# A state-space stage: half the output bias added to the state in place, the doubling moved into the sum

**Profile.** One profiled execution on the slowest core, in us unless ns is written; L12 is line 12 of the kernel. 1 busy time (PEld: TensorE's weight loads), 2 busy tenths in 40 slices (PEclk: granted clock), 3 DMA queues, 4 the chain that ended last, 5 costly groups with the idle time before them and its releaser, 6 DMA issues. The chain is left out here.

```text
span 2089.2 us, 39471 instructions
## 1 busy us (share of the span) xinstructions
PE 1803.3 (86%) x14845; PEld 1603.2 (77%) x14940; DVE 1194.7 (57%) x2534; ACT 990.4 (47%) x1957; POOL 432.5 (21%) x666
## 2 busy tenths in 40 slices
PE   2699999957999999477768858859999999999998
PEld 1577777746878887255568858859999999999998
DVE  2566776635676766488746658843454444444443
ACT  1367767642555555455555545533343333333431
POOL 3534433011111110244338900000000000000000
PEclk9799999978999999699979989979999999999999
DMA  5866666518877773630000033130000000000000
GB/s 162 174 123 132 133 137 129 94 42 183 174 161 162 156 155 63 208 102 1 0 1 1 1 119 120 60 115 6 10 10 20 10 10 10 20 10 10 10 15 11
DMA packets 107275, 159.95 MB, mean 77 GB/s; under 512 B 13424, under 2 KB 85872, under 8 KB 103152
## 3 DMA queue, kind: packets, MB, share of 16 engines
q1 hardware_dynamic: 102032, 154.14, 30.4%
q10 hardware_dynamic: 5120, 4.20, 1.1%
HBM read 107.97 MB, written 49.81 MB: 76 GB/s over the span
## 5 line engine op out<-in xcount | busy, mean ns | idle before, releaser
L2112 ACT ACTIVATE ffn_slots<-ps,ffn_sh 128x256 f32<-128x256 f32 x256 | 107.6, 472 | 320.9 <-PE ps L2018 320.6
L2018 PE MATMUL ps<-ffn_uT_hi,h 128*128 128x256 f32 x1024 | 243.9, 282 | 2.5 <-DVE ffn_uT_lo L2172 2.5
L2018 PE MATMUL ps<-ffn_gT_lo,ffn_h 128*128 128x256 f32 x1024 | 243.8, 281 | 0.0
L2018 PE MATMUL ps<-ffn_uT_lo,h 128*128 128x256 f32 x1024 | 243.7, 281 | 0.0
L2018 PE MATMUL ps<-ffn_gT_hi,ffn_h 128*128 128x256 f32 x1024 | 243.7, 281 | 0.0
L2018 PEld LDWEIGHTS ps<-ffn_uT_hi,h 128*128 128x128 f32 x1024 | 192.7, 188 | 2.7 <-DVE ffn_uT_lo L2172 2.7
L2018 PEld LDWEIGHTS ps<-ffn_gT_hi,ffn_h 128*128 128x128 f32 x1024 | 192.7, 188 | 0.0
L2018 PEld LDWEIGHTS ps<-ffn_gT_lo,ffn_h 128*128 128x128 f32 x1024 | 192.7, 188 | 0.0
L2018 PEld LDWEIGHTS ps<-ffn_uT_lo,h 128*128 128x128 f32 x1024 | 192.7, 188 | 0.0
L218 POOL TENSOR_TENSOR shifted<-moments,eps 128x2 f32<-128x2 f32 (+1 forms) x24 | 9.7, 405 | 847.7 <-DVE moments L189 847.7
L679 ACT ACTIVATE cross_probs<-ps 128x512 f32<-128x512 f32 x192 | 115.4, 602 | 108.3 <-PE ps L489 70.5
(11 more groups left out here) (425 smaller groups left out, 5332.8 us busy)
## 6 DMA issues: line engine op xcount, KB each, us to landing
latent_split<-latent_qk_hi SPq DMA_DIRECT2D x16, 512.0 KB, 3.3
latent_split<-latent_qk_lo SPq DMA_DIRECT2D x16, 512.0 KB, 4.2
queries<-latent_split SPq DMA_DIRECT2D x32, 256.0 KB, 5.0
keys<-latent_split SPq DMA_DIRECT2D x32, 256.0 KB, 6.5
cross_split<-cross_qk_hi SPq DMA_DIRECT2D x16, 512.0 KB, 3.2
cross_split<-cross_qk_lo SPq DMA_DIRECT2D x16, 512.0 KB, 4.5
queries<-cross_split SPq DMA_DIRECT2D x32, 256.0 KB, 5.2
keys<-cross_split SPq DMA_DIRECT2D x32, 256.0 KB, 6.7
```

Of the source, the lines that this page charges most:

```text
L2018: last = nc.tensor.matmul(out_ap, a, b, start=start and n == 0, stop=stop and n == 1, **kw)
L2112: last = nc.scalar.activation(slots[:, p % 2, a], halved(HIDDEN_BANK + p % 2)[:, a, :], ACT.Gelu, scale=scales[:, 2 * p + a:2 * p + a + 1])
```

**Starting point.**

| what | us |
|---|---|
| median of 3 runs | 2094.0 (2083.96 to 2097.06) |
| the profiled execution | 2090.99 |
| its span, first to last instruction | 2089.2 |
| TensorE busy in the span | 1803.3 |
| VectorE busy | 1194.7 |
| ScalarE busy | 990.4 |
| GpSimd busy | 432.5 |
| the slots of the state-space stage, about | 1065 to 1206 |

**Reference program.**

```python
def _L1_attn_ref(T, norm_scale, in_w, ...):
    rms = jnp.sqrt(jnp.mean(T * T, axis=-1, keepdims=True) + EPS)
    Tn = T / rms * norm_scale
    xz = Tn @ in_w.T + in_b
    x, z = jnp.split(xz, 2, axis=-1)
    gate = jax.nn.sigmoid(z)
    ...  # depthwise convolution over 3 rows, pointwise product: x_conv
    y_f = _ssm(x_conv, f_win, ...)             # h = h * Abar + u * Bbar, along the rows
    y_b = jnp.flip(_ssm(jnp.flip(x_conv, axis=1), b_win, ...), axis=1)
    y = (y_f + y_b) * gate
    y = y @ out_w.T + out_b
    return T + y

x = _layernorm(x + _L1_attn_ref(x, ...), axis=-1)
```

**Change tried.**

`base` and the doubling on GpSimd are gone. Once, at the start of the block, GpSimd makes `half_b`, half the output bias. `add_half_bias(i)` then adds `half_b` to the state rows themselves, in place. VectorE's sum, which was bank + `base`, becomes state x 2 + bank in one instruction: 2 x (x + b/2) = 2x + b. The wait for `rows_added` on GpSimd, which kept `base` from being overwritten, falls away; the drain now stands in front of the add.

```diff
-        normed, base = sb("normed", [P, 2 * TT, D]), sb("base", [P, 2 * TT, D])
+        normed, half_b = sb("normed", [P, 2 * TT, D]), sb("half_b", [P, 1, D])
...
-                def double_state(i):
-                    if i >= 2:
-                        pool.wait_ge(rows_added, i - 1)
-                    nc.gpsimd.tensor_scalar(base[:, tiles(i)], state(i), 2.0, None, ALU.mult)
+                def add_half_bias(i):
                     pool.drain()
-                    nc.gpsimd.tensor_tensor(base[:, tiles(i)], base[:, tiles(i)], out_b[:].to_broadcast([P, TT, D]), ALU.add).then_inc(based, 1)
+                    nc.gpsimd.tensor_tensor(state(i), state(i), half_b[:].to_broadcast([P, TT, D]), ALU.add).then_inc(based, 1)
...
                 nc.gpsimd.memset(ms_eps[:], D * RMS_EPS)
+                nc.gpsimd.tensor_scalar(half_b[:], out_b[:], 0.5, None, ALU.mult)
                 pool.drain()
...
-                        double_state(s)
+                        add_half_bias(s)
...
-                    nc.vector.tensor_add(core.rows[:, tiles(i)], halved(O_BANK), base[:, tiles(i)]).then_inc(rows_added, 1)
+                    nc.vector.scalar_tensor_tensor(core.rows[:, tiles(i)], state(i), 2.0, halved(O_BANK), ALU.mult, ALU.add).then_inc(rows_added, 1)
```

**Predicted.** POOL's (GpSimd's) instruction list was taken as the bound: 17.5 us over first and ten steady slots plus 1.4 at the end make 18.9, giving 2072.1 from 2091.0 or 2075.1 from 2094.0; put at 2073 us, range 2064 to 2083.

**After the run.** Run time went down by 1.1%.

The changed kernel takes 2067.3 us (median of 6 runs, 2063.0 to 2068.8) against 2092.5 of the kernel before (median of 6, 2084.0 to 2097.1): a ratio of 0.989, 95% interval 0.9873 to 0.9907, so 1.1% faster. The forecast was 2073 with a range of 2064 to 2083. The time lies in the range, but the profile is not that of the likeliest case: the steady slot came out at 6.14 us, not 6.77.

The account below looks back on a forecast made before the run.

Parts of the forecast that it names:

- the likeliest case: POOL (GpSimd) stays the bound with steady slots near 6.8 us; time 2069 to 2077 us; chance 0.66.
- The 6.77 us: POOL's forecast steady slot: 8.36 us less the 1.59 us that the change takes off.
- the doubling with its gap: On POOL's list in each steady slot, L1589 and the gap behind it go: 1.59 us per slot.
- half_b is hidden: At the stage's start, one more POOL instruction, 0.52 + 0.14 us, fits into L1609's 0.90 us wait for ScalarE: no cost.
- The first slots: Ahead of the ten steady slots POOL is not alone; the edge correction comes at 1100.17 instead of 1101.71 us.
- Rival A2: New sum keeps POOL out 0.68 us per slot (sign: L1611 or L1616 stretched); 2080.5 us; chance 0.15 with neighbours.
- B: POOL's saved time returns as L1596 waiting for L1540, the loop through TensorE being longer; 2089 to 2091 us; chance 0.07.
- C: The new rhythm keeps TensorE's granted clock low, its slot up to 12.3 us; 2130 us; chance 0.04.
- POOL stays the bound and its whole 1.59 us counts: Steady slots: TensorE's 6.15 us and the 5.4 us loop through all engines lie below POOL's 6.77, so 1.59 counts per slot.
- rival A1: POOL's small instructions lose 1.32 us of stretching per slot, TensorE's 6.15 takes over; 6.2 us more, 2067; chance 0.08.
- the 1.4 us at the end: End of the stage: the last sum no longer waits for L1591, starting at 1200.35 instead of 1201.74; 1.4 us gained.

Follow-up runs that it names:

- the first experiment: Changed kernel with one more GpSimd instruction per slot, a 128x128 doubling before the add's drain: 2076.6 us, beside 2088.1 of the kernel before.

**Why the prediction was right and where it was wrong.**

**Right: what the edit costs on POOL.** POOL was the bound, the doubling with its gap was worth 1.59 us a slot, the add takes 1.30, the new sum 0.68, the vanished wait was worth nothing and half_b is hidden (it took 0.86 us instead of 0.52, and the first L1606 still waited 0.44 for ScalarE). The first slots were right too: the edge correction forecast for 1100.17 came at 1099.73; counted from the first edge correction of the stage it is 24.1 us where 23.7 had been forecast. Rival A2 (the new sum keeps POOL out) is refuted by the run with the sum alone. One of its signs did come, L1616 stretched (now L1613), but not from the new sum, as the run with the decay in PSUM shows. Of B the sign came and not the price: the edge correction waits for L1540 in the steady slots, but this costs POOL only 0.15 us each. C did not occur: the clock was 1.00.

**Wrong: "POOL stays the bound and its whole 1.59 us counts".** The step behind it is the one with which rival A1 was put aside: "L1601 to L1605 follow L1596 at once, and so does the scan". That is a fact of a stage in which POOL is late. The scan needs two things, the edge correction and VectorE's L1650 in front of it on its own list. Before, the correction came last in every steady slot, because even with the lesser stretching POOL's list was 8.37 - 0.81 = 7.56 us, above TensorE's 6.15. With the doubling gone it is 5.97, below 6.15, and L1650 comes last. The scan then starts 0.74 us behind the correction instead of 0.23, behind the starts of minus_mean and rstd, and the stretching falls from 1.50 to 0.69. That is rival A1, which had been given 0.08, in all but offset and the normalised rows. The prediction priced the stretching at its old value and at nothing; it did not work the slot out with the scan released from the other side. Its ten slots were 67.7 us and came out at 61.3.

The trace of before held a warning. The prediction took the scan's wait for POOL from the one slot of the earlier trace rows, 2.30 us, and found 0.7 us left of it. In the next slot the scan waited 0.79:

```profile
1152.13 1.39 DVE L1659 TENSOR_TENSOR_SCAN ssm_states<-ssm_decay,ssm_driven 64x256 f32<-64x256 f32 x2 [0.79 <-POOL ssm_driven L1596]
```

So it was, between 0.79 and 0.94, in five of the eleven scans from 1101.94 to 1185.60. That is less than the 1.59 us that the change takes off POOL's list: if VectorE's own list kept its times, the scan had to come to wait for that instead.

**The 6.77 us were not a miscalculation.** One late slot is enough to get them, to 0.02 us, to the end of the stage. The program has two rhythms (lasting lengths of the steady slot) at this place, 6.14 and 6.79, and each keeps itself going. The first live slots choose: in the kernel after, POOL waits there for L1540, as its last edge correction ahead of the ten slots shows, enters the steady part early and stays so.

```profile
1093.35 0.19 POOL L1593 TENSOR_TENSOR ssm_driven<-ssm_driven,ssm_edges 128x2 f32<-128x2 f32 x1 [2.13 <-ACT ssm_driven L1540]
```

The prediction had read that POOL "is not alone" there, and took only the new start from it, not the consequence.

**Wrong: the 1.4 us at the end.** The prediction gave POOL's edit credit for a sum that no longer waits, and took the distance behind the last correction as made of TensorE's and VectorE's lists. It counted contention one way only, VectorE lengthening POOL. At the end the add comes right behind the offset, starts ahead of VectorE's L1670, and makes that one wait: 1.49 instead of 0.42 us, TensorE behind it. What the last sum gained (2.12 us of wait became 0.69) is lost again: 1.07 us at L1670 and some 0.5 by the later scan.

The Trainium skill ("SBUF — State Buffer", Who interferes with whom) has both directions in one sentence: "Issue order, not op shape, decides who blocks." The runs agree: in a steady slot before, POOL's 0.20 us became 0.61 behind the scan; at the end of the stage after, VectorE's 0.42 us became 1.49 behind POOL's add. The prediction used the rule in one direction only, VectorE ahead of POOL.

**The sum.** 18.9 us were forecast and 24.5 came in the profiled execution. The first of the ten slots came 0.4 earlier than forecast (1099.73, 1100.17), the ten slots gave 6.4 more (67.7 - 61.3), what lies behind them 1.6 less (from 1161.05 to 1177.62 it is 16.6 us, where 16.4 - 1.4 = 15.0 had been forecast), and some 0.4 came behind the stage: 18.9 + 0.4 + 6.4 - 1.6 + 0.4 = 24.5. The stage's first edge correction came 0.83 us earlier, ahead of the steps that the prediction moves; over the ten traces it lies between 1075.57 and 1080.90, with no order by kernel, so this part is scatter. That the time is the one of rival A1 (2067) is partly chance: A1 had POOL's list at 5.45, without stretching; it is 5.97, and that it still is below 6.15 is what makes the two agree.

**Open:** the point from which the early rhythm tips over. POOL's 5.97 us against a loop of 5.97 (TensorE shortened) did not do it, 6.59 against 6.14 (the first experiment) did; nothing between was run. Also open is what decides the clock behind TensorE's last wait. The last 12 products lie behind a wait of 2.02 to 2.08 us in nine of the ten traces: in three they took 1.65 to 1.68 us, all at a granted clock of 1.00, in the other six 1.74 to 2.88 us, at clocks from 0.92 down to 0.50. A wait of this length went either way.

**What to carry to other kernels.**

When an edit makes a late engine early, the instructions that it released are from then on released by something else, and what they collide with changes: work out the slot once for each possible releaser, and look at the first slots to see which rhythm they start. Price contention for both engines, by which of the two starts first at that place. An edit that shortens a bound can gain more than its own length when the bound was partly made of a collision that its lateness brought about.

**What the runs showed of the hardware that was not expected.**

- A loop of engines with the same instructions ran in two lasting rhythms, 6.14 and 6.79 us per slot, and a single delay of 3.1 us switched from one to the other for the remaining nine slots.
- Reading one scan operand from PSUM instead of SBUF left the scan at 1.39 us for two and took 1.2 us off each slot of the kernel before (8.37 to 7.15), all of it in another engine's instructions.
- The same VectorE instruction over 128x256 took 0.42 us with no add beside it and 1.49 us behind a GpSimd add over 128x512 that had started 0.5 us earlier (1169.45 and 1169.94).
- TensorE's granted clock was 0.51 behind a wait of 2.03 us in one execution and 1.00 behind a wait of 2.04 us in another; over nine executions with such a wait the 12 products behind it took from 1.65 to 2.88 us.
